# Row transform of the modes with 64 output rows per product, and two buffers for x

## The edit

The real and imaginary modes of an image sit in partitions 0 to 63 and 64 to 127 of `om`. A third tile between the two `om` buffers now holds the same modes with the halves exchanged and one of them negated (`turned_om`), so that one product gives the real and the imaginary row results together, 64 output rows, from one half of the cosine and sine table `eh`. The tile is loaded by two more reads of `modes_o` per image and negated by GpSimd in four pieces. For odd images the turned tile comes first in memory, so the other half of `eh` is used and the sign is turned around. The mean correction of `om` is made in the turned tile too for odd images. `XU` goes from 3 to 2.

```diff
@@ -690,7 +690,7 @@
     NY = H // 4
     NG = B * NY
     NXC = H // RC
-    XU = 3
+    XU = 2
     RING = 16
     ZW = W + 2
     PH = P
@@ -712,7 +712,8 @@
     with ExitStack() as ctx:
         sb = lambda name, shape, dt=F32: ctx.enter_context(nc.sbuf_tensor(name, shape, dt))
         sem = lambda name: ctx.enter_context(nc.semaphore(name))
-        om = [sb(f"b_om{i}", [P, NKY, C]) for i in range(2)]
+        omr = sb("b_om", [P, 3, NKY, C])
+        om, turned_om = [omr[:, 2 * i, :, :] for i in range(2)], omr[:, 1, :, :]
         xm = sb("b_xm", [P, NKX, NKY])
         oc = sb("b_oc", [P, NKX, NKY])
         th = sb("b_th", [P, H, C], F32R)
@@ -736,7 +737,7 @@
         of = lambda name, bn: col[f"{name}{bn % 2}"]
         terms = sb("b_terms", [P, 2, 11])
         eh = con("eh").rearrange("p (f h) -> p f h", f=2)
-        om_in, xm_in = sem("om_in"), sem("xm_in")
+        om_in, xm_in, omr_in, omr_ready = map(sem, ("om_in", "xm_in", "omr_in", "omr_ready"))
         x_in = [sem(f"bx_in{u}") for u in range(XU)]
         oc_turned, oc_evac, oc_first = sem("oc_turned"), sem("oc_evac"), sem("oc_first")
         squares_done, part_ready, group_done, var_ready, sd_ready = map(sem, ("squares_done", "part_ready", "group_done", "b_var_ready", "sd_ready"))
@@ -762,7 +763,7 @@
         TB0 = 6
         t_slot = lambda bn, hf, q: q % TB0 if bn == 0 and hf == 0 else q % 2
 
-        LOAD_XM, LOAD_OM, TURN = (0, 5), (2, 3), (8, 9, 10, 11)
+        LOAD_XM, LOAD_OM, TURN, LOAD_OMR, NEG_OMR = (0, 5), (2, 3), (8, 9, 10, 11), (12, 13), (15, 16, 17, 18)
         GROUP, NORMS, ROOT_SD, ROOT_FRO, HIGH_W = 15, 18, 18, 20, 29
         PIECES_AT = (9, 10, 11, 12, 13, 14, 16, 17, 19, 28, 29, 30, 31)
         T_LATER = 20
@@ -832,6 +833,7 @@
             def t_bank(bn, hf, q):
 
                 if hf == 0 and q == 0:
+                    pe.wait_ge(omr_ready, 4 * bn + 4)
                     pe.wait_ge(om_fixed, bn + 1)
                     pe.wait_ge(fro_ready, bn + 1)
                 first = bn == 0 and hf == 0
@@ -839,14 +841,14 @@
                     pe.wait_ge(t_lo, q - TB0 + 1 + GIVEN)
                 if not first and (hf == 1 or q >= 2):
                     pe.wait_ge(t_lo, bn * NTB + (hf * NHB + q - 1) + GIVEN)
+                odd = bn % 2
                 for i in range(CT):
                     for half in range(2):
                         c = CT * q + i + half * (C // 2)
-                        for f in range(2):
-                            lo = 64 * half + 32 * f
-                            last = nc.tensor.matmul(ps[lo:lo + NKY, S0 + t_slot(bn, hf, q), i * HH:(i + 1) * HH],
-                                                    om[bn % 2][:, :, c], eh[:, f, hf * HH:(hf + 1) * HH],
-                                                    start=True, stop=True)
+                        lo = 64 * half
+                        last = nc.tensor.matmul(ps[lo:lo + 2 * NKY, S0 + t_slot(bn, hf, q), i * HH:(i + 1) * HH],
+                                                omr[:, odd:odd + 2, :, c].rearrange("p f y -> p (f y)"),
+                                                eh[:, odd, hf * HH:(hf + 1) * HH], start=True, stop=True)
                 last.then_inc(t_done, 1)
 
             def y_pixels(g):
@@ -953,6 +955,13 @@
                 act.dma_start(om[bn % 2][NKX * ri:NKX * ri + NKX, :, :].rearrange("p y o -> p (y o)"),
                               modes_o[ri, bn]).then_inc(om_in, 16)
 
+            def load_omr(bn, ri):
+
+                if bn > 0:
+                    act.wait_ge(t_done, bn * NTB + GIVEN)
+                lo = NKX * (1 - ri)
+                act.dma_start(turned_om[lo:lo + NKX, :, :].rearrange("p y o -> p (y o)"), modes_o[ri, bn]).then_inc(omr_in, 16)
+
             def load_xm(bn, piece):
                 act.wait_ge(part_ready, bn + GIVEN)
                 rows = slice(NKX // 2 * piece, NKX // 2 * (piece + 1))
@@ -1038,6 +1047,8 @@
                 load_om(0, ri)
             for piece in range(2):
                 load_xm(0, piece)
+            for ri in range(2):
+                load_omr(0, ri)
             for q in range(NOT):
                 take_modes(0, q)
             root_sd(0)
@@ -1066,6 +1077,9 @@
                 ri = next_image_at(k, LOAD_OM)
                 if ri is not None:
                     load_om(b + 1, ri)
+                ri = next_image_at(k, LOAD_OMR)
+                if ri is not None:
+                    load_omr(b + 1, ri)
                 turn = next_image_at(k, TURN)
                 if turn is not None:
                     take_modes(b + 1, turn)
@@ -1144,6 +1158,10 @@
                 step.settle()
                 step.start(v.tensor_copy(mean_row[:, :], ps[:, S0 + 1, 0:C]))
                 step.settle()
+                if bn % 2:
+                    dve.wait_ge(omr_ready, 4 * bn + 4)
+                    v.scalar_tensor_tensor(turned_om[64:65, 0, :], mean_row[64:65, :], float(-NPIX), turned_om[64:65, 0, :],
+                                           ALU.mult, ALU.add)
                 v.scalar_tensor_tensor(om[bn % 2][0:1, 0, :], mean_row[0:1, :], float(-NPIX), om[bn % 2][0:1, 0, :],
                                        ALU.mult, ALU.add).then_inc(om_fixed, 1)
                 dve.wait_ge(sig_done, bn + 1)
@@ -1304,12 +1322,23 @@
                 nc.gpsimd.tensor_tensor(rows, rows, mrow[k // NB % 2][:, :].unsqueeze(1).broadcast_to([P, RB, C]), ALU.add)\
                     .then_inc(m1_ready, 1)
 
+            def negate(bn, piece):
+
+                pool.wait_ge(omr_in, bn * 32 + 32)
+                some = turned_om[:, 8 * piece:8 * piece + 8, :].rearrange("p y o -> p (y o)")
+                nc.gpsimd.tensor_scalar(some, some, con("sgn"), -1.0 if bn % 2 else 1.0, ALU.mult, ALU.mult).then_inc(omr_ready, 1)
+
+            for piece in range(4):
+                negate(0, piece)
             for g in range(NF):
                 diffs(g)
             for k in range(NBLK):
                 for g in banks_at(k):
                     diffs(g)
                 add_mean(k)
+                piece = next_image_at(k, NEG_OMR)
+                if piece is not None:
+                    negate(k // NB + 1, piece)
 
 
 _INS = ["x", "L0_conv_w_pos_r", "L0_conv_w_pos_i", "L0_conv_w_neg_r", "L0_conv_w_neg_i", "L1_conv_kernels"]
```

## What the kernel has to compute

```python
def _L0_conv_ref(u, w_pos_r, w_pos_i, w_neg_r, w_neg_i):
    u_ft = jnp.fft.rfft2(u, axes=(1, 2))
    top = einsum('bxyi,ioxy->bxyo', u_ft[:, :32, :32, :], w_pos)
    bot = einsum('bxyi,ioxy->bxyo', u_ft[:, h - 32:, :32, :], w_neg)
    out_ft = zeros; out_ft[:, :32, :32, :] = top; out_ft[:, h - 32:, :32, :] = bot
    return jnp.fft.irfft2(out_ft, s=(h, w), axes=(1, 2))

x = x + _L0_conv_ref(_gn(x), w_pos_r, w_pos_i, w_neg_r, w_neg_i)
x = x + conv3x3(_gn(x), kernels)      # NHWC, stride 1, padding 1
```

## The kernel as it stood

| what | value |
|---|---|
| time, median of 3 runs | 2805.67 us (2805.03 to 2807.73) |
| profiled execution, its own time | 2807.16 us |
| profiled execution, span | 2805.5 us, mean granted clock 0.970 |
| TensorE matmul busy | 2573.5 us (92%) |
| VectorE busy | 2440.2 us (87%) |
| ScalarE busy | 1624.0 us (58%) |
| GpSimd busy | 1094.9 us (39%) |
| chain that ended last | TensorE 45%, VectorE 23%, issue 4%, ScalarE 1% |

### Profiler output for the unedited kernel

How to read it: one execution, slowest core, us unless ns; L and a number is a source line. 1 busy time by engine, 2 the same in 40 slices (tenths; PEclk the granted TensorE clock), 3 DMA queues, 4 the chain that set the end, 5 groups by cost and what they waited for, 6 DMA issues and landing times.

```text
span 2805.5 us, 78881 instructions
## 1 busy us (share of the span) xinstructions
PE 2573.5 (92%) x32683; PEld 2202.0 (78%) x32683; DVE 2440.2 (87%) x3757; ACT 1624.0 (58%) x2155; POOL 1094.9 (39%) x904
## 2 busy tenths in 40 slices
PE   4999998555479999999999999999999999999999
PEld 1443344344479999999999999999999999999998
DVE  5777777544289999999999999999999999999998
ACT  4767776111167566656755665666667566656654
POOL 3334433221124444444444444444444444444444
PEclk9999999787889999999999999999999999999999
DMA  9999996999745556555655655565556556545554
GB/s 279 333 323 306 324 308 191 290 348 351 223 117 139 142 132 164 141 136 132 166 140 131 161 144 129 141 162 144 129 150 153 134 138 154 151 122 144 129 152 114
DMA packets 1138273, 516.80 MB, mean 184 GB/s; under 512 B 540052, under 2 KB 1129876, under 8 KB 1135892
## 3 DMA queue, kind: packets, MB, share of 16 engines
q1 hardware_dynamic: 1095092, 437.54, 57.6%
q10 hardware_dynamic: 36480, 50.33, 5.9%
q0 software_dynamic: 6368, 24.12, 2.6%
HBM read 360.95 MB, written 150.99 MB: 182 GB/s over the span
## 4 chain that ended last, share of the span: by engine, by line
PE 45%; DVE 23%; issue 4%; ACT 1%; DVEq 0%; DMA 0%; ACTq 0%
PE ps L903 31%; DVE b_zl L1220 7%; PE ps L877 5%; PE ps L864 5%; DVE b_th L1204 3%; PE ps L847 3%; DVE b_ob L1234 2%; DVE b_vb L1215 2%; DVE b_ob L1235 2%; DVE b_ob L1239 2%; DVE b_vb L1216 2%; PE ps L815 1%; ACT b_zh L1030 0%; DVE b_wl L1179 0%; DMA b_om<-modes_o 0%
## 5 line engine op out<-in xcount | busy, mean ns | idle before, releaser
L1296 POOL TENSOR_TENSOR b_vb<-b_yb 128x512 f32<-128x512 f32 x512 | 529.2, 1056 | 1075.6 <-ACT b_yb L1020 1075.6
L1220 DVE SCALAR_TENSOR_TENSOR b_zl<-b_vb,b_sc,b_zh 128x1024 f16<-128x1024 f32 x512 | 659.6, 1316 | 22.1 <-ACT b_zh L1030 17.0
L903 PE MATMUL ps<-b_wh,b_zh 128*128 128x192 f16 (+2 forms) x6080 | 620.9, 238 | 7.2 <-DVE b_ob L1235 6.3
L1030 ACT ACTIVATE b_zh<-b_vb,b_sc 128x1024 f16<-128x1024 f32 x512 | 580.9, 1147 | 71.6 <-DVE b_vb L1216 65.2
L903 PE MATMUL ps<-b_wl,b_zh 128*128 128x192 f16 (+2 forms) x6080 | 618.2, 238 | 0.0
L903 PE MATMUL ps<-b_wh,b_zl 128*128 128x192 f16 (+2 forms) x6080 | 618.2, 238 | 0.0
L903 PEld LDWEIGHTS ps<-b_wh,b_zh 128*128 128x128 f16 x6080 | 494.0, 98 | 58.7 <-issue 19.0
L903 PEld LDWEIGHTS ps<-b_wh,b_zl 128*128 128x128 f16 x6080 | 495.0, 98 | 23.2
L903 PEld LDWEIGHTS ps<-b_wl,b_zh 128*128 128x128 f16 x6080 | 494.9, 98 | 23.2
L1020 ACT ACTIVATE b_yb<-ps 128x512 f32<-128x512 f32 x512 | 284.2, 608 | 375.8 <-PE ps L877 372.8
L1239 DVE SCALAR_TENSOR_TENSOR b_ob<-ps,b_sc,b_ob 128x512 f32<-128x512 f32 x512 | 382.8, 748 | 27.7 <-DVE b_ob L1235 1.4
(11 more groups left out here) (155 smaller groups left out, 2945.1 us busy)
## 6 DMA issues: line engine op xcount, KB each, us to landing
room<-x SPq DMA_DIRECT2D x256, 512.0 KB, 5.8
b_xt<-x SPq DMA_DIRECT2D x256, 512.0 KB, 6.0
out<-b_ob SPq DMA_DIRECT2D x256, 512.0 KB
modes_x<-a_xc POOLq DMA_DIRECT2D x8, 1024.0 KB, 6.2
room<-L_conv_w_pos_r SPq DMA_DIRECT2D x2, 4096.0 KB, 29.5
room<-L_conv_w_pos_i ACTq DMA_DIRECT2D x2, 4096.0 KB, 36.2
late<-L_conv_w_pos_r SPq DMA_DIRECT2D x2, 4096.0 KB, 37.2
late<-L_conv_w_pos_i ACTq DMA_DIRECT2D x2, 4096.0 KB, 44.2
```

Source lines behind the costliest of these rows:

```text
L903: last = nc.tensor.matmul(ps[:, CV + i, (row + q0) * C:(row + q1) * C], z[:, pair % RING, part, :], w[:, part, q0:q1, :].rearrange("p q o ...
L1030: nc.scalar.activation(z_slot(zh, g), v_slot(g), ACT.Copy, scale=of("rstd", g // NY)).then_inc(z_hi, 1)
L1220: v.scalar_tensor_tensor(z_slot(zl, g), v_slot(g), of("rstd", g // NY), z_slot(zh, g), ALU.mult, ALU.subtract).then_inc(z_lo, 1)
L1296: nc.gpsimd.tensor_tensor(vb[:, g % 4, :, 0:2, :], cols[:, :, :, 0:PH], cols[:, :, :, 1:1 + PH], ALU.subtract)\
```

## On the chip

Change in run time: +0.45%.

| what | before | after |
|---|---|---|
| median of the comparison | 2805.67 us | 2819.08 us (2817.20 to 2822.44) |
| ratio after / before, 95% interval | | 1.0045 [1.0035, 1.0056] |
| profiled execution, span | 2805.5 us | 2817.1 us |
| mean granted clock | 0.970 | 0.971 |

A forecast was written before the change was run, and what follows sets the result against it. TensorE was taken to set the pace in the last stage, VectorE close behind. From 2805.5 us, 0.07 us over 120 banks saves 8 us, the additions hidden: 2797.5 us, range 2787 to 2808.

The forecast's parts named there:

- the step that failed: Row-transform bank, last stage: 64-row records cost 0.114/2 = 0.057 us each, 16 make 0.91 us a bank against 1.06 before.
- the 0.15 us to be saved: Row-transform bank on TensorE: what stays of halving the records, after most is given back by their lower overlap.
- VectorE's room: Last-stage blocks: VectorE, busy about 8.0 us a block, would allow a gain of up to 0.2 to 0.3 us.
- the 0.07 us counted: Gain counted per bank over the 120 banks among the blocks, 8 us, since VectorE's waits are coupled to TensorE's.
- Both hide: Four added GpSimd passes per image, about 1.06 us each, and two added reads of modes were to cost no time.
- some 14 us: With two buffers, x is asked for nearly two blocks before use and lands in 6.0 us; no wait expected.
- The way to the other side that was named: 64-row products of the two halves do not overlap: bank 1.82 us, 91 us added, about 2897 us; slower had chance 0.15.

## Looking back

### Why the forecast of 2797.5 us was wrong

The forecast was a gain of 8 us; the change costs 13.4 us. Its parts:

**The bank, and the step that failed.** The forecast priced a 64-row record at half of a full-width one, 0.114/2 = 0.057 us, "16 x 0.057 = 0.91 us a bank", and set this against the whole bank of before, 1.06 us. The rate was nearly right, in part by luck: two 64-row records start together every 0.113 us, 0.0565 us a record, but the 0.114 us came from dividing a run of eight full-width records by eight, and inside that run they start every 0.109 us. What was wrong is what it was compared with. The records of a bank come in rounds: four 32-row records before, two 64-row records after, start together, then there is a gap. Before, too, a bank is eight rounds, of 0.109 us, 0.87 us in all, and the other 0.19 us lie at its ends; they stay, 0.20 us after. With them the forecast's own numbers give 0.91 + 0.20 = 1.11 us, which is what the kernel after takes. Dividing 1.06 us by 32 had spread the fixed ends over the records and made the narrow ones look dearer than they are. So the 0.15 us to be saved was never there.

**The main cause of the measured outcome.** Half as many, twice as wide records fill the same 128 output columns in a round, load the same 128 weight columns and stream the same 128: nothing is saved. Each round takes 0.113 instead of 0.109 us and each bank 0.05 us more, 6.4 us over the blocks, the largest single part of the 11.6 us in the span. With the 32-row products put back alone, every block with a bank fell from 8.36 to 8.31 us and the kernel took 2814.5 us. With the streamed columns halved a round still took 0.112 us, with the weight columns halved 0.109 us, and only with both halved 0.059 us: a round takes the longer of the two. (The bank went from 1.11 us to 1.05, 1.03 and 0.62 us; 0.05 us of each of these steps lies at its ends.) The Trainium skill, page "TensorE: Matmul & The Clock Gate", section "LDWEIGHTS (loading the stationary operand)", gives the columns over 1.2 in ns for a load. By it two loads of 64 columns are an estimated 107 ns a round; the 0.112 us of the run with half the columns streamed is 5 ns above that. For the 0.2 us at the ends the page "TensorEngine Tiling (Array Packing)" of the Trainium skill, section "Key Properties", has a reason: a change of the tiling mode drains TensorE. No run here took the change of mode away, so this reason was not tested. The traces show ends of 0.19 and 0.20 us with 32-row and 64-row records and of 0.15 us in the runs with something halved, and they also show a gap without a change of width: the second record of the waves (the eight just ahead of the bank), with 128 output rows like the first, starts 0.20 us after the first, the later ones every 0.12 us. Nor was it tested why two 64-row records need 4 ns more than four 32-row ones.

**VectorE's room.** The forecast read VectorE's busy time as "up to 0.2 to 0.3 us a block" of room and counted on 0.07 us. Busy time leaves out the gaps that the order of its work makes. As the bank shrank from 1.11 to 1.03 us the block shrank with it, from 8.36 to 8.28 us; with the bank at 0.62 us the blocks stopped at 8.20 us, with TensorE waiting for VectorE. So the room was 0.11 us of 8.31: less than the busy time promised, but enough for the 0.07 us counted. This is not the step that failed. It bounds what any shorter bank can give: with 0.62 us the blocks of the whole kernel gained 7.5 us, or 11.3 us without their waits for x.

**"Both hide": the reads and the negations.** Neither did. The four negations ahead of the first block run beside VectorE's short operations on the way to the first bank and double or triple four of them; that way is 1.6 us longer in the kernel after, and 1.5 to 2.3 us longer in the five other runs that have the negations, while it is 20.6 us with two buffers alone as before. In the kernel after 1.4 of the 1.6 us are these four operations; no run was made with only the negations left out. The negations inside the blocks cost nothing: blocks 15 to 19, where they run, have the same length to 0.01 us. The added read in block 12 meets a chunk of x, and three of eight images wait, 3.0 us in all; the same three images waited in every run with the read there, 3.2 to 5.4 us in all. With two buffers alone there were no such waits and the kernel took 2807.0 us against 2807.9; with the read moved one block earlier there were none either, with two buffers still. So it is the added read at that place. Whether a third buffer would have kept the waits away is not shown: no run had the reads and three buffers. It is likely, since in the kernel before a chunk of x asked for at that place is used 24 us later. The forecast's "some 14 us" from request to use was 9.5 us, because it left out that x is asked for in the same queue behind the stores of the block before.

**The way to the other side that was named**, products of 64 rows that do not overlap, did not happen: pairs start within 0.01 us of each other. It would have cost 91 us. The real loss is small and comes from three small terms, 6.4 + 3.0 + 1.6 = 11.0 us. Less 0.7 us in block 8 and the last blocks, and with 1.2 us from phases that the change does not touch and 0.1 us between the first bank and the first block, they make the 11.6 us of the span.

### What to carry to other kernels

Here products with few output rows already ran side by side, and a round of them cost what filling the 128 columns once costs; making them wider and fewer saved nothing. Take the rate from the starts of the records inside a run of them, and keep what lies at the ends of the run as a term of its own, on both sides of the comparison. Before pricing a gain on the engine that sets the pace, find out how far the time follows when that engine's work is shortened; neither the next engine's busy time nor the chain that the profile follows told it here.

### What the runs showed of the hardware

- A round of side-by-side float32 records took the longer of weight load and streaming, each about 0.11 us for 128 columns: 0.109 us with the load halved, 0.112 us with the streaming halved, 0.059 us with both halved.
- VectorE operations of 0.16 to 0.28 us that read two tensors of SBUF took 0.52 to 0.65 us while GpSimd ran float32 128x512 operations, and ended within 0.01 to 0.12 us after one of these; begun after the last of them, such an operation took 0.17 us.
- With 9.5 us from request to use, a chunk of x in two reads of 512 KB, whose median landing is 6.0 us, came 1.9 us late when another 512 KB read was asked for 0.24 us after the first of them: its second read took 10.7 us to land.
